# First attention of a two-layer cross-attention model: score products on four strips of 32 rows, value products on alternating column halves

### Which function is being tuned?

```python
qk = jnp.einsum('bhsd,bhtd->bhst', qh, kh) / jnp.sqrt(jnp.float32(dh))
C = qk * D                                  # D = exp(log_D - max_log_D), the decay matrix
normalizer = jnp.maximum(jnp.abs(C.sum(-1, keepdims=True)), jnp.exp(-max_log_D))
h = jnp.einsum('bhst,bhtd->bhsd', C / (normalizer + EPS), vh)
mean = h.mean(-1, keepdims=True)
var = ((h - mean) ** 2).mean(-1, keepdims=True)
hn = (h - mean) / jnp.sqrt(var + LN_EPS)
...
x = x + jnp.tanh(g_xattn[0]) * _L0_xattn_ref(_layernorm(x), ctx, ctx, ...)
x = x + jnp.tanh(g_ffn[0]) * _L0_ffn_ref(_layernorm(x), ...)
x = x + jnp.tanh(g_xattn[1]) * _L1_xattn_ref(...)   # then the second feed-forward, with experts
```

### What was edited?

The score matmuls contract over 32 rows (two heads) in place of 128: four strips of rows and two batches make eight float32 matmuls a tile, each 32 rows by 64 keys against 128 query columns, with two masked query copies (even and odd heads) in place of four. Strips 0 and 1 write partitions 0 to 63 and strips 2 and 3 partitions 64 to 127, even strips in one bank and odd ones in the next; a tile has two banks, so two tiles have the four. TensorE's order becomes scores(n+1), decay(n+2), values(n). The keys are read from the turned context, so that the padded copy, its loads and its memsets go, and the values get a tensor of their own, loaded without a wait. ScalarE makes one masked copy in place of three. The value product becomes eight matmuls, 64 columns of `c_t` against 34 columns, that write partitions 0 to 63 and 64 to 127 in turn and leave only used blocks, so ScalarE reads them with two instructions over 128 partitions in place of four over 64.

```diff
@@ -133,8 +133,8 @@
     sm = m.at
     W = DH0 + 1
     QUARTERS, QT = 4, TILES // 4
-    MASKS, SCORE_BANKS, AHEAD = 4, 4, 2
-    ACT_MASKS = 3
+    MASKS, AHEAD = 4, 2
+    PARITIES, ACT_MASKS = 2, 1
     G_ROW, MAX_ROW, K = S, S + 3 * NH0, S + 3 * NH0 + 24
     context = m.C[:, :, :].rearrange("p i f -> p (i f)")
     ig, fg = m.gates[:, :, 0:NH0], m.gates[:, :, NH0:2 * NH0]
@@ -154,15 +154,8 @@
                 sp.dma_start(context[:, P * QT * k:P * QT * (k + 1)], m.ctx_t[:, P * QT * k:P * QT * (k + 1)]).then_inc(sm.ct_in[k], 16)
             sp.dma_start(m.gate_bias[:, :], m.gate_b.partition_broadcast(P)).then_inc(sm.bias_in, 16)
             sp.dma_start(m.out_w_rows[:, :], m.out_w.partition_broadcast(P)).then_inc(sm.out_w_in, 16)
-
-            for r in range(2):
-                src = m.ctx_t[S * r:S * (r + 1), :].rearrange("p (b t) -> p b t", t=S)
-                for half in range(2):
-                    batches = slice(B // 2 * half, B // 2 * (half + 1))
-                    sp.dma_start(m.k_pad[S * r:S * (r + 1), batches, r, :], src[:, batches, :]).then_inc(sm.keys_in, 16)
-            sp.wait_ge(sm.context_done, 1 + QUARTERS)
             for k in range(QUARTERS):
-                sp.dma_start(m.C[:, quarter(k), :], m.ctx_v[:, quarter(k), :]).then_inc(sm.c_in[k], 16)
+                sp.dma_start(m.V[:, quarter(k), :], m.ctx_v[:, quarter(k), :]).then_inc(sm.c_in[k], 16)
             sp.wait_ge(sm.sums, 1)
             for k, w in enumerate((m.w_gate, m.w_up)):
                 sp.dma_start(m.gu_raw[:, 3 * k:3 * k + 2, :], w[0:2 * P].rearrange("(c p) f -> p c f", p=P)).then_inc(m.ffn0_loaded, 16)
@@ -191,9 +184,6 @@
         @block.gpsimd
         def _(pool):
             step = Chain(pool, m.const_step)
-            for r in range(2):
-                step.link(pool.memset(m.k_pad[S * r:S * (r + 1), :, 1 - r, :], 0.0))
-            pool.sem_inc(sm.padded, 1)
             step.link(pool.memset(m.ident[:, :], 0.0))
             step.link(pool.affine_select(out=m.ident[:, :], in_=m.ident[:, :], compare_op=ALU.not_equal, fill=1.0,
                                          base=0, pattern=[[-1, P]], channel_multiplier=1))
@@ -205,7 +195,8 @@
             step.link(pool.affine_select(out=m.head_mask[:, :], in_=m.head_mask[:, :], compare_op=ALU.is_ge, fill=0.0,
                                          base=DH0 - 1, pattern=[[DH0, NH0]], channel_multiplier=-1))
             step.link(pool.tensor_tensor(m.q_mask[:, :], m.head_mask[:, 0:MASKS], m.head_mask[:, MASKS:NH0], ALU.add))
-            step.link(pool.tensor_scalar(m.q_mask[:, :], m.q_mask[:, :], DH0 ** -0.5, None, ALU.mult))
+            step.link(pool.tensor_tensor(m.q_mask[:, 0:PARITIES], m.q_mask[:, 0:PARITIES], m.q_mask[:, PARITIES:MASKS], ALU.add))
+            step.link(pool.tensor_scalar(m.q_mask[:, 0:PARITIES], m.q_mask[:, 0:PARITIES], DH0 ** -0.5, None, ALU.mult))
             pool.sem_inc(sm.masks, 1)
 
             left, right = m.build[:, 0, :], m.build[:, 1, :]
@@ -253,7 +244,7 @@
                 rows, slot = slice(QT * NH0 * k, QT * NH0 * (k + 1)), slice(QT * NH0 * (k % 2), QT * NH0 * (k % 2 + 1))
                 for r in range(2):
                     half = slice(S * r, S * (r + 1))
-                    pool.tensor_tensor(m.values[half, slot, r, 0:DH0], m.C[half, quarter(k), :].rearrange("p i (h d) -> p (i h) d", d=DH0),
+                    pool.tensor_tensor(m.values[half, slot, r, 0:DH0], m.V[half, quarter(k), :].rearrange("p i (h d) -> p (i h) d", d=DH0),
                                        m.value_mean[half, rows].unsqueeze(2).to_broadcast(heads), ALU.subtract).then_inc(sm.values, 1)
                 pool.wait_ge(sm.values, 2 * (k + 1))
 
@@ -315,14 +306,14 @@
 
             def queries(g):
                 dve.wait_ge(sm.xt_out, g + 1)
-                for k in range(ACT_MASKS, MASKS):
+                for k in range(ACT_MASKS, PARITIES):
                     ins = dve.tensor_scalar(m.q_masked[:, k, 512 * g:512 * (g + 1)], m.stage_xt[g % 2], m.q_mask[:, k:k + 1], None, ALU.mult)
                 ins.then_inc(sm.q_rest, 1)
 
             def value_mean(k):
                 dve.wait_ge(sm.c_in[k], 16)
                 mean = m.value_mean[:, QT * NH0 * k:QT * NH0 * (k + 1)]
-                step.link(dve.tensor_reduce(mean, m.C[:, quarter(k), :].rearrange("p i (h d) -> p (i h) d", d=DH0), AX, ALU.add))
+                step.link(dve.tensor_reduce(mean, m.V[:, quarter(k), :].rearrange("p i (h d) -> p (i h) d", d=DH0), AX, ALU.add))
                 dve.tensor_scalar(mean, mean, 1.0 / DH0, None, ALU.mult).then_inc(sm.value_mean, 1)
 
 
@@ -418,7 +409,9 @@
                 dve.wait_ge(sm.exped, n + 1)
                 dve.wait_ge(sm.scored, n + 1)
                 reach(dve, sm.av_done, n - 1)
-                dve.tensor_tensor(m.c_t[z][:, :], banks[n % SCORE_BANKS], m.decay[n % len(m.decay)][:, :], ALU.mult).then_inc(sm.weighed, 1)
+                product = m.banks[:, 1024 * z:1024 * (z + 1)].rearrange("p (b x) -> p b x", b=2)[:, :, 0:256]
+                dve.tensor_tensor(m.c_t[z][:, :].rearrange("p (b x) -> p b x", b=2), product,
+                                  m.decay[n % len(m.decay)][:, :].rearrange("p (b x) -> p b x", b=2), ALU.mult).then_inc(sm.weighed, 1)
 
             def normalizers(k):
                 z, part = k % 2, slice(QT * NH0 * k, QT * NH0 * (k + 1))
@@ -563,8 +556,7 @@
             def context_gates(tiles):
                 for n in tiles:
                     pe.wait_ge(sm.ct_in[n // QT], 16)
-                    ins = pe.matmul(gate_columns(n), context[:, P * n:P * (n + 1)], m.gate_w[:, 1, :], start=n == 0, stop=False)
-                ins.then_inc(sm.context_done, 1)
+                    pe.matmul(gate_columns(n), context[:, P * n:P * (n + 1)], m.gate_w[:, 1, :], start=n == 0, stop=False)
 
             pe.wait_ge(sm.gate_w, 1)
             context_gates(range(16))
@@ -590,11 +582,13 @@
             pe.transpose(banks[6][:, P:2 * P], m.gmax_t[:, 1, :], m.ident[:, :]).then_inc(sm.gmax_turned, 1)
 
             def scores(n):
-                reach(pe, sm.weighed, n - SCORE_BANKS + 1)
+                reach(pe, sm.weighed, n - 1)
                 for c in range(2):
-                    ins = pe.matmul(banks[n % SCORE_BANKS].rearrange("p (k c s) -> p k c s", k=MASKS, c=2)[:, :, c, :],
-                                    m.k_pad[:, 2 * n + c].rearrange("p r t -> p (r t)"),
-                                    m.q_masked[:, :, P * n + S * c:P * n + S * (c + 1)], start=True, stop=True)
+                    keys = slice(P * n + S * c, P * n + S * (c + 1))
+                    for strip in range(4):
+                        rows, half = slice(32 * strip, 32 * (strip + 1)), slice(S * (strip // 2), S * (strip // 2 + 1))
+                        ins = pe.matmul(banks[2 * (n % 2) + strip % 2][half, 0:256].rearrange("p (e c s) -> p e c s", e=2, c=2)[:, :, c, :],
+                                        context[rows, keys], m.q_masked[rows, :, keys], start=True, stop=True)
                 ins.then_inc(sm.scored, 1)
 
             def decay(n):
@@ -608,23 +602,23 @@
 
                 tile = m.values[:, NH0 * (n % (2 * QT)):NH0 * (n % (2 * QT) + 1), :, :].rearrange("p (c k) r w -> p k c (r w)", c=2)
                 for k in range(MASKS):
-                    ins = pe.matmul(banks[6 + n % 2][:, 4 * W * k:4 * W * (k + 1)], m.c_t[n % 2][:, P * k:P * (k + 1)], tile[:, k], start=True, stop=True)
+                    for c in range(2):
+                        ins = pe.matmul(banks[6 + n % 2][S * c:S * (c + 1), 2 * W * k:2 * W * (k + 1)], m.c_t[n % 2][:, P * k + S * c:P * k + S * (c + 1)],
+                                        tile[:, k, c], start=True, stop=True)
                 ins.then_inc(sm.av_done, 1)
 
             pe.wait_ge(sm.q_out, GROUPS)
             pe.wait_ge(sm.q_rest, GROUPS)
             pe.wait_ge(sm.gates_out, 1)
-            pe.wait_ge(sm.padded, 1)
-            pe.wait_ge(sm.keys_in, 64)
-            for n in range(AHEAD):
-                scores(n)
+            scores(0)
             pe.wait_ge(sm.row_max, 1)
             pe.wait_ge(sm.rows_in, 32)
             for n in range(AHEAD):
                 decay(n)
             for n in range(TILES):
+                if n + 1 < TILES:
+                    scores(n + 1)
                 if n + AHEAD < TILES:
-                    scores(n + AHEAD)
                     decay(n + AHEAD)
                 values(n)
 
@@ -692,12 +686,9 @@
                 act.wait_ge(sm.av_done, n + 1)
                 reach(act, sm.hidden, k - 1)
                 reach(act, sm.x_added, k - 1)
-                for c in range(2):
-                    half = slice(S * c, S * (c + 1))
-                    sums = banks[6 + n % 2][half, 0:2 * NH0 * W].rearrange("p (k c r w) -> p c r k w", c=2, r=2, w=W)[:, c]
-                    act.activation(m.hsq[k % 2][half, i].rearrange("p (r k) d -> p r k d", r=2), sums[:, :, :, 0:DH0], ACT.Square)
```

(11 more changed lines are left out.)

### What did one profiled run look like?

One profiled execution on the slowest core, in us unless ns is written; L12 is line 12 of the kernel. 1 busy time (PEld: TensorE's weight loads), 2 busy tenths in 40 slices (PEclk: granted clock), 3 DMA queues, 4 the chain that ended last, 5 costly groups with the idle time before them and its releaser, 6 DMA issues. The chain is left out here.

```text
span 354.4 us, 4794 instructions; the slowest of 8 cores (344.7 to 354.4 us)
## 1 busy us (share of the span) xinstructions
PE 251.3 (71%) x1518; PEld 191.6 (54%) x1518; DVE 234.7 (66%) x550; ACT 177.6 (50%) x393; POOL 113.3 (32%) x153
## 2 busy tenths in 40 slices
PE   0689955798897991037465367795969539999976
PEld 0689943687786870032221232451459427888853
DVE  4899779777888887865789747720750353877750
ACT  2159840377578995419485442450350116757520
POOL 8881042205345635138352000775000000012140
PEclk9999999699999997557886555558995555999995
DMA  5899733000000000001389461197302300600000
GB/s 143 251 192 139 175 124 84 11 0 0 2 0 3 0 1 2 0 1 7 72 277 220 56 68 22 29 212 151 85 2 27 35 0 3 220 20 0 2 0 30
DMA packets 53892, 23.61 MB, mean 67 GB/s; under 512 B 41284, under 2 KB 49324, under 8 KB 53564
## 3 DMA queue, kind: packets, MB, share of 16 engines
q1 hardware_dynamic: 53580, 23.32, 30.1%
q10 hardware_dynamic: 288, 0.00, 0.0%
HBM read 20.09 MB, written 3.23 MB: 66 GB/s over the span
## 5 line engine op out<-in xcount | busy, mean ns | idle before, releaser
L611 PEld LDWEIGHTS banks<-values,c_t 128*128 128x128 f32 x256 | 34.1, 196 | 10.9 <-DVE c_t L421 6.9
L1550 POOL TENSOR_TENSOR KT<-KT,stage_xt 128x512 f32<-128x512 f32 x7 | 9.0, 1290 | 91.5 <-DVE stage_xt L1583 91.5
L611 PE MATMUL banks<-values,c_t 128*128 128x68 f32 x256 | 33.5, 274 | 4.6 <-DVE c_t L421 4.5
L595 PE MATMUL banks<-q_masked,k_pad 128*128 128x256 f32 x128 | 36.5, 412 | 0.0
L421 DVE TENSOR_TENSOR c_t<-banks,decay 128x512 f32<-128x512 f32 x32 | 21.9, 690 | 10.5 <-PE banks L611 7.1
L1635 ACT ACTIVATE W_raw<-banks,b_cols 128x512 f32<-128x512 f32 x32 | 21.1, 684 | 11.1 <-PE banks L1656 9.5
L595 PEld LDWEIGHTS banks<-q_masked,k_pad 128*128 128x128 f32 x128 | 23.8, 205 | 2.6 <-issue 0.3
L688 ACT ACTIVATE decay<-banks 128x512 f32<-128x512 f32 x32 | 19.0, 597 | 11.8 <-PE banks L602 11.5
L256 POOL TENSOR_TENSOR values<-C,value_mean 64x1024 f32<-64x1024 f32 x8 | 15.5, 1936 | 28.7 <-DVE value_mean L326 28.0
L566 PE MATMUL banks<-gate_w,C 128*128 128x16 f32 x64 | 14.5, 372 | 11.6 <-DMA C<-in_ctx_t_dram 11.6
L698 ACT ACTIVATE hsq<-banks 64x128 f32<-64x128 f32 x64 | 17.3, 270 | 9.9 <-PE banks L611 9.5
(11 more groups left out here) (332 smaller groups left out, 669.0 us busy)
## 6 DMA issues: line engine op xcount, KB each, us to landing
X<-in_x_dram SPq DMA_DIRECT2D x4, 512.0 KB, 9.5
C<-in_ctx_t_dram SPq DMA_DIRECT2D x4, 512.0 KB, 10.4
k_pad<-in_ctx_t_dram SPq DMA_DIRECT2D x4, 512.0 KB, 10.5
C<-in_ctx_v_dram SPq DMA_DIRECT2D x4, 512.0 KB, 8.5
W_raw<-in_W_dram SPq DMA_DIRECT2D x1, 2048.0 KB, 13.1
rel_dram<-C SPq DMA_DIRECT2D x8, 256.0 KB, 3.7
W_raw<-rel_dram SPq DMA_DIRECT2D x8, 256.0 KB, 7.9
C<-weight_dram SPq DMA_DIRECT2D x2, 1024.0 KB, 6.4
```

The source lines that it names most:

```text
L595: ins = pe.matmul(banks[n % SCORE_BANKS].rearrange("p (k c s) -> p k c s", k=MASKS, c=2)[:, :, c, :], m.k_pad[:, 2 * n + c].rearrange("p r ...
L611: ins = pe.matmul(banks[6 + n % 2][:, 4 * W * k:4 * W * (k + 1)], m.c_t[n % 2][:, P * k:P * (k + 1)], tile[:, k], start=True, stop=True)
```

### What were the times without the change?

| what | value |
|---|---|
| time, median of 3 runs | 356.67 us (356.47 to 358.9) |
| the profiled execution's own time | 356.56 us |
| its span on the slowest core (core 2) | 354.4 us |
| spans of the 8 cores | 344.7 to 354.4 us |
| busy over the span: PE, DVE, ACT, POOL | 71%, 66%, 50%, 32% |
| 20 to 50 us (head): PE, DVE, ACT busy | 29.19, 26.54, 23.03 us of 30 |
| 80 to 140 us (loop): PE, DVE, ACT, POOL busy | 52.56, 47.78, 45.94, 27.64 us of 60 |
| 140 to 160 us (tail): PE, DVE, ACT busy | 1.98, 16.12, 6.86 us of 20 |
| 208 value records after 80 us, two to a float32 matmul | 26 tiles |

### Faster or slower?

New time over old: 1.028, so slower.

The changed kernel takes 367.2 us (median, 366.03 to 369.21) against 357.0 us for the kernel before, timed beside it: a ratio of 1.028, with a 95% interval of 1.022 to 1.034. It is slower.

What follows compares the result with a forecast made beforehand. The prediction took TensorE to pace the first attention's loop before the change and VectorE after it. With 8 us from the loop and 0.5 us from the head, 356.7 - 8.5 = 348.2 us; it predicted 348.5 us, range 342.5 to 356.5.

Steps and rivals of the forecast that it cites:

- Strips and halves run side by side, so TensorE needs 1.15 us a tile at the full clock: First attention's loop: scores 0.45 us in place of 0.9, values 0.45 us; TensorE about 1.15 us a tile.
- TensorE's clock stays at the level it had: First attention's loop: unstated assumption behind the sum, which priced TensorE at about 1.15 us a tile.
- the strongest way to the slower side: First attention's loop: TensorE falls to 1.2 GHz, 2.13 us a tile, about 362 us; slower by over 1% 0.12.
- the first scores: Sign for the 1.2 GHz level: first score records took 450 ns each, twice the 225 ns of later ones.
- VectorE then sets the pace, with about 8 us to gain: First attention's loop: VectorE about 1.75 us a tile in place of 2.2; 8 us taken of a possible 15.
- ScalarE saves two instructions a tile: First attention's loop: ScalarE saves two instructions of about 270 ns in each tile.
- The head gives 0.5 us: Head before the loop: TensorE's work stays, ScalarE's saved copies were hidden, loop waits for gate rows; 0.5 us.

### Why was the prediction wrong?

The prediction was 348.5 us, faster, with a range of 342.5 to 356.5 us; measured were 367.2 us against 357.0 us.

**The main cause: with score matmuls on strips of 32 rows TensorE runs the loop of the first attention almost wholly at its 1.2 GHz level, where the kernel before runs all but a few tiles at 2.4 GHz.** The decay matmul, which the change leaves alone, takes 0.61 us in place of 0.38 us; a tile takes 2.60 us in place of 1.98 us; and the loop, 79.2 us in place of 66.0 us. When matmuls put into TensorE's waits, and a second decay matmul in every tile without such a filler, held the full clock on all cores, the kernel with the same strips and halves took 352.5 us, 0.984 of the kernel before in place of 1.028: more work, and less time. The low level goes with the strips and not with the halves (the value products on 64-column halves of the array). With strips and the old value products the kernel took 386.8 us, at 0.61 us for the decay on every core; with the old scores and the halves it took 356.1 us, at 0.38 us in nearly all tiles. The first of these two runs also had the changed order of TensorE's work and the lighter head, which no run took from the strips.

Point by point:

- *Strips and halves run side by side, so TensorE needs 1.15 us a tile at the full clock.* The direction was right and the size too small. On the one core that reached the full clock by itself for some tiles, a tile took 1.51 us: 0.60 for scores (0.45 was forecast), 0.32 for decay (about 0.22), 0.59 for values (0.45). Part of that appears when forms alternate. With halves alone, decay rose from 0.22 to 0.31 us and scores from 0.91 to 0.97 us, though neither was touched. The Trainium skill says in "TensorEngine Tiling (Array Packing)", Key Properties, that changing the tiling mode drains TensorE. These 0.15 us a tile agree with that, but no run isolates a drain.
- *TensorE's clock stays at the level it had.* This is the step that failed: the sum priced every tile at the full clock, 1.15 us for TensorE, and seven of eight cores ran every tile at the low level, 2.60 us. That level was named as the strongest way to the slower side, but slower by over 1% was given a chance of 0.12, and the price was 2.13 us a tile, 362 us in all. The tile measured 2.60 us (1.06 for scores, 0.54 for decay, 1.00 for values), as scores and values had been put at 0.85 us each, and the kernel 367.2 us.
- *The evidence for the low level stood in the profile of before, and was weighed too lightly.* In the head TensorE was busy 29.19 of 30 us, yet its transposes of 128 columns took twice the time of transposes of the same size late in the kernel, so it was at the low level, though the clock column reads 1.00 there. The prediction pointed to the first scores instead, 450 ns a record against 225 ns later; but TensorE was busy only 2.66 of the 7 us from 50 to 57 us ahead of them. Two lines of core 2, from the head and from the second attention:

```profile
22.44 1.09 PE L549 MATMUL banks<-ident,num 128*128 128x128 f32 x4
254.20 1.04 PE L1405 MATMUL banks<-ident,soft 128*128 128x128 f32 x8
```

  In the second attention the granted clock even fell while TensorE worked without a gap, on matmuls of 16 columns. Core 0 (PE, PEld, DVE, ACT and POOL busy, then the clock):

```profile
262.00:264.00 2.00, 2.00 (x32) 2.00 (x30) 0.22 (x1) 0.27 (x1) 0.00 (x0) 1.00 0.04 8
264.00:266.00 2.00, 2.00 (x32) 2.00 (x31) 0.00 (x0) 0.00 (x0) 0.00 (x0) 0.58 0.00 0
```

  A TensorE that is always busy is therefore no sign of a full clock in this kernel. The Trainium skill says in "TensorE: Matmul & The Clock Gate", What's actually happening, that "the default state is throttled, and activity releases the throttle". The runs agree as far as the loop was entered at the full clock on all eight cores once the wait ahead of it was filled; but the changed loop stayed low for 79 us though it was busy nearly all of that time, and there the measurement decides.
- *VectorE then sets the pace, with about 8 us to gain.* It never came to that: VectorE waited 21.5 us for the scores of the changed kernel. The pace of 1.75 us a tile doesn't come out of the figures it was drawn from: 47.78 us of VectorE over 26 tiles is 1.84 us. With the full clock held, the loop was 4.3 us shorter than before (61.7 against 66.0 us), about half of what was forecast, with the added matmuls in it.
- *ScalarE saves two instructions a tile.* Right: its squares went from 17.3 to 8.9 us. With the halves and this saving alone the kernel took 0.996 of the time before, no difference that can be measured.
- *The head gives 0.5 us.* It gave 2.0 us, four times that and still small: the first decay matmul came at 61.8 us in place of 63.8 us. TensorE's last gate product ended at 45.1 us in place of 47.4 us (medians of the cores), though its first began no earlier (10.9 and 10.5 us); from 20 to 45 us it was busy 24.6 us in place of 22.6 us, with the DMA engines' share of that stretch at about 0.35 in place of 1.0. The prediction had read the busy time of the slowest core alone, where little idle time was left. What the lighter loads gave and what ScalarE's saved copies gave wasn't taken apart.

What isn't settled: why a loop with strips regains the full clock so seldom. The kernel before has waits of VectorE too, falls to 1.2 GHz behind one, and is back a tile later; in the profiled execution the changed kernel did so on one core in eight, after seven tiles and once more near the end. With the decay matmul issued twice or three times in every tile the level rose early in the loop on three and on six cores, and was lost for good at the first long wait. The runs show which work holds or loses the level, not the rule behind it.

### What carries over to other kernels?

Before matmuls are packed into strips of the array, find in the trace at which clock the surrounding loop runs and what its neighbours of similar form get; price the new form at both levels, as the low level can take more than packing gives. Watch a matmul that the change doesn't touch: its record length tells the level, even where the clock column doesn't. If TensorE has waits in such a loop, filling them with matmuls that the result doesn't need can be worth more than it costs: here it turned 1.028 into 0.990 of the time before, and with a second decay matmul in the other tiles, into 0.984.

### What did the runs show of the hardware that was not expected?

- The same instructions ran at 2.60 us and at 1.51 us a tile on one core within one execution, and the step down came behind a wait of 4.34 us. In other runs with strips it came behind 3.69, 3.03 and 2.83 us, and behind 1.23 us on six cores of eight. Waits of 0.9 and 1.2 us were passed at the full clock on all cores, with two decay matmuls in a tile.
- In the kernel before, a TensorE busy without a gap went from a granted clock of 1.00 (262 to 264 us) to 0.50 (266 to 268 us) on core 0, on matmuls of 16 columns on 64-column halves.
- More matmuls in each tile did not lift the level back. With the decay matmul three times in a tile (512 columns each over 112 rows), all eight cores ran at 3.45 us a tile behind the long wait, where 1.94 us had been the pace of six of them ahead of it.
- Strips alone were slower than strips with halves, 386.8 against 367.2 us. At 1.2 GHz the full value products cost 1.74 us a tile and the halves 1.00 us, so the halves, worth 0.11 us a tile at the full clock, were worth 0.61 us (3.21 against 2.60 us) there.
